# Two cross-attention layers on one core: the layer norm of x1 on another engine, and new orders for every engine

## Chip, core and metric

The kernel runs on one core of one Trainium2 chip. The metric is the device time of one execution in microseconds (us), the median of several runs. A core has TensorE (PE in the profile, its weight loads PEld), VectorE (DVE), ScalarE (ACT), GpSimd (POOL) and SyncE (SP), each with its own queue of instructions that runs in order; semaphores join them.

## What is computed

x and ctx are 16 matrices of 64 x 256. All is in float32. Layer 0 attends over the 256 columns, layer 1 over the 64 rows with 16 heads, and a feed-forward of width 1024 follows:

```
# layer 0, per batch: y = ctx, C = 64, N = 256
energy    = (w_qk y)^T (w_qk x)                       # 256 x 256
attention = softmax(energy, axis=-1)
attention = attention / (1e-7 + attention.sum(axis=1))
x_r       = relu(w_t (x - (w_v x + b_v) attention) + b_t)
x1        = x + x_r
# layer 1, rows of x1 against rows of ctx, D = 256, 16 heads of 16
q = layer_norm(x1, ln1) @ q_w + q_b;  k = ctx @ k_w + k_b;  v = ctx @ v_w + v_b
hidden = softmax(q k^T / 4) v @ cproj_w + cproj_b + x1
out    = hidden + gelu(layer_norm(hidden, ln2) @ fc_w + fc_b) @ proj_w + proj_b
```

## The kernel before

Two batches make a pair, 128 rows on the 128 partitions, so there are eight pairs n = 0 to 7. There is no loop over the engines' work: each engine's program is a list of calls, written out by hand (GpSimd lines 388 to 404, ScalarE 533 to 559, VectorE 760 to 803, TensorE 1049 to 1102). Each call waits for the semaphores of its inputs. In TensorE's list stand further waits between the calls: they keep a call from writing to one of the eight PSUM banks before its last reader is done. Which bank a result lies in is given by tables (lines 210 to 219).

**Layer 0.** quad(n) (line 899) makes u of pair n-1 (make_u), the energy of pair n-1, w_t x of pair n-3 (wtx) and gx of pair n, which is the Gram matrix w_qk^T w_qk times x. VectorE moves gx and u out of PSUM (evict_gx, evict_u, lines 621 and 625) and takes the maxima of the energy (energy_max, 639); ScalarE takes exponentials with row sums (energy_exp, 457); VectorE inverts the sums, GpSimd scales u by them (scale_u, 340). mix(n) (909) multiplies u and attention, and gives the column sums too. ScalarE inverts those by a logarithm and an exponential (colsum_ln, colsum_inv), VectorE ends the pair: mix_normed, relu_in, residual, mean and variance (lines 649 to 668 and 596). GpSimd makes 1/std (x1_inverse_std, 320). Then comes x1_norm (line 670, on VectorE), and TensorE transposes its result xn (turn_x1, 928), ScalarE puts the weights of the norm to it (norm_weight, 478). xn has two buffers.

**Layer 1.** make_queries (963) are plain float32 products, which TensorE runs in four passes. Keys, values and feed-forward are split in a high and a low fp32r part and made in three products each (make_keys, make_values, fc, project). scores(n) (972) fills four banks, SCORES_BANK[n] and the three behind it. VectorE takes their maxima (scores_max, 676) and subtracts them (scores_shifted, 682, two halves), ScalarE takes exponentials, VectorE sums, GpSimd multiplies by the inverse (probs_normed, 371). turn_probs, heads, cproj and turn_hidden follow. The pairs go through the feed-forward two at a time: 32 calls fc(k), each followed by a gelu on ScalarE and by split_high and split_low on VectorE, and eight calls project(n).

**First steps.** TensorE starts with keep_warm(4), float32 products of ones, and nudge, bf16 products of ones. fill(2) and make_gx(0, True) add idle tiles (820 to 828), products of ones on parts of the array that are free. evict_gram, evict_vec0, evict_wt, evict_gx(0) and evict_wtv is VectorE's order there. Loads are issued by SP, ScalarE and GpSimd; the ctx rows of pairs 2 and 3, which turn_ctx(0, 1) turns, are two transfers (load_swapped(sp, 2), line 265).

## Time and profile before

| | before |
|---|---|
| median of 3 runs | 145.91 us (145.55 to 146.47) |
| profiled execution | 145.45 us, span 143.4 us |
| TensorE busy | 136.2 us, 95% of the span |
| VectorE, ScalarE, GpSimd busy | 107.0, 100.8, 82.9 us |
| quad(3) starts, scores(0) starts, fc(0) starts | 14.7, 44.0, 83.0 us |
| a quad, a mix, make_keys (one of four) | 1.45, 1.87, 1.5 us |
| one make_queries, a turn_ctx or turn_probs, a turn_x1 | 0.98, 0.44, 0.22 us |
| scores, heads, cproj, one fc, one project | 0.73, 0.6, 0.76, 0.71, 2.8 us |

The span reaches from the first to the last instruction of the program; 2.05 us of the profiled time lie around it. The durations of TensorE's steps are those from the start of one step to the start of the next where nothing is waited for. A matmul's end is modelled and overlaps what follows, so 95% busy isn't 95% of the peak.

### The profile page before, as it was taken

The numbers are of one execution on the slowest core, as the hardware profiler recorded it, in microseconds if no ns is written. First come the engines' busy times: TensorE is split into PE (matmuls) and PEld (weight loads), VectorE is DVE, ScalarE is ACT, GpSimd is POOL, SyncE is SP. The second block draws the span as 40 slices with busy tenths as digits, with TensorE's granted clock in tenths as the row PEclk, the third lists the DMA queues.
The fourth block names the chain that finished last, engine by engine and source line by source line (L and its number), as shares of the span: only waits on it lengthen the run. The fifth ranks groups of instructions, "written<-read, shape, count | busy, mean of one in ns | idle before, by whom it ended". The sixth has DMA issues, their size and how long they took to land.

```text
span 143.4 us, 4529 instructions
## 1 busy us (share of the span) xinstructions
PE 136.2 (95%) x1705; PEld 110.0 (77%) x1705; DVE 107.0 (75%) x284; ACT 100.8 (70%) x252; POOL 82.9 (58%) x143
## 2 busy tenths in 40 slices
PE   7889999999999989999879999999999999999992
PEld 6655656677766657678657797889998999999992
DVE  1458899758999998999998999885638515892621
ACT  1948667988799669759999889999586656560300
POOL 7307877787799686866798766894770532000000
PEclk9999999999999999999999999999999999999999
DMA  3799720040302200200000000000110011001111
GB/s 83 197 258 281 199 107 2 6 147 2 73 5 73 73 5 0 78 2 5 2 0 5 5 0 0 5 0 5 39 37 5 0 37 39 5 0 37 37 39 38
DMA packets 6681, 6.91 MB, mean 48 GB/s; under 512 B 942, under 2 KB 6084, under 8 KB 6660
## 3 DMA queue, kind: packets, MB, share of 16 engines
q1 hardware_dynamic: 6052, 5.96, 13.9%
q0 software_dynamic: 160, 0.26, 1.0%
q10 hardware_dynamic: 448, 0.39, 1.0%
q8 instruction: 14, 0.23, 0.7%
q14 instruction: 7, 0.06, 0.1%
HBM read 5.57 MB, written 1.05 MB: 46 GB/s over the span
## 4 chain that ended last, share of the span: by engine, by line
PE 72%; ACT 10%; DVE 6%; issue 3%; DVEq 0%; ACTq 0%
PE psum L808 65%; PE psum L996 5%; ACT att L464 4%; ACT vals L449 2%; DVE smax L678 2%; DVE nmax L642 1%; PE psum L1020 1%; ACT x1T L413 1%; DVE psums L698 1%; ACT probs L492 1%; ACT prT L499 1%; DVE uext L634 1%; ACT hidf L413 0%; DVE probs L688 0%; PE psum L931 0%
## 5 line engine op out<-in xcount | busy, mean ns | idle before, releaser
L529 ACT ACTIVATE ys<-psum,vec 128x256 f32<-128x256 f32 x32 | 14.6, 474 | 11.8 <-PE psum L808 10.0
L464 ACT ACTIVATE att<-psum,nmax 128x256 f32<-128x256 f32 x32 | 14.9, 474 | 8.0 <-DVE nmax L642 7.9
L374 POOL TENSOR_TENSOR probs<-probs,pinv 128x512 f32<-128x512 f32 x16 | 16.8, 1055 | 6.1 <-DVE pinv L703 5.9
L808 PE MATMUL psum<-hidT_hi,wfc_hi 128*128 128x256 f32 x64 | 19.6, 306 | 0.0
L808 PE MATMUL psum<-wpj_hi,ff_hi 128*128 128x256 f32 x64 | 18.3, 285 | 0.0
L346 POOL TENSOR_SCALAR us<-uext,rinv 128x128 f32<-128x128 f32 x32 | 13.1, 425 | 8.3 <-DVE uext L634 5.1
L808 PE MATMUL psum<-hidT_hi,wfc_lo 128*128 128x256 f32 x64 | 17.9, 279 | 0.0
L808 PE MATMUL psum<-hidT_lo,wfc_hi 128*128 128x256 f32 x64 | 17.9, 279 | 0.0
L808 PE MATMUL psum<-wpj_lo,ff_hi 128*128 128x256 f32 x64 | 17.8, 278 | 0.0
L808 PE MATMUL psum<-wpj_hi,ff_lo 128*128 128x256 f32 x64 | 17.8, 278 | 0.0
L808 PE MATMUL psum<-att,us 128*64 128x256 f32 x128 | 15.6, 385 | 0.0
L745 DVE CAST ff_hi<-ys 128x256 fp32r<-128x256 f32 x32 | 9.8, 312 | 6.8 <-ACT ys L529 6.6
L642 DVE TENSOR_REDUCE nmax<-psum 128x2 f32<-128x512 f32 x16 | 10.7, 684 | 4.4 <-PE psum L808 4.3
L750 DVE TENSOR_TENSOR ff_lo<-ys,ff_hi 128x256 fp32r<-128x256 f32 x32 | 13.1, 421 | 0.7
L808 PEld LDWEIGHTS psum<-att,us 128*64 128x64 f32 x128 | 8.5, 136 | 5.7 <-issue 1.5
L808 PEld LDWEIGHTS psum<-hidT_hi,wfc_hi 128*128 128x128 f32 x64 | 12.0, 188 | 0.8 <-POOL hidT_lo L384 0.2
L756 DVE TENSOR_TENSOR rows<-psum,rows 128x256 f32<-128x256 f32 x8 | 3.4, 424 | 12.2 <-PE psum L808 12.2
L808 PEld LDWEIGHTS psum<-wpj_hi,ff_lo 128*128 128x128 f32 x64 | 12.1, 189 | 0.0
L808 PEld LDWEIGHTS psum<-wpj_hi,ff_hi 128*128 128x128 f32 x64 | 12.0, 188 | 0.1
L808 PEld LDWEIGHTS psum<-hidT_lo,wfc_hi 128*128 128x128 f32 x64 | 12.0, 188 | 0.1
L808 PEld LDWEIGHTS psum<-wpj_lo,ff_hi 128*128 128x128 f32 x64 | 12.0, 188 | 0.0
L808 PEld LDWEIGHTS psum<-hidT_hi,wfc_lo 128*128 128x128 f32 x64 | 12.0, 188 | 0.0
(124 smaller groups left out, 386.0 us busy)
## 6 DMA issues: line engine op xcount, KB each, us to landing
wstage<-in_L_xattn_fc_w_dram SPq DMA_DIRECT2D x4, 256.0 KB, 4.3
wstage<-in_L_xattn_proj_w_dram SPq DMA_DIRECT2D x4, 256.0 KB, 2.7
out_dram<-rows SPq DMA_DIRECT2D x8, 128.0 KB, 1.7
ys<-in_ctx_dram SPq DMA_DIRECT2D x2, 256.0 KB, 5.1
...
rows<-in_x_dram ACTq DMA_DIRECT2D x2, 128.0 KB, 2.5
...
ys<-in_ctx_dram SPq DMA_DIRECT2D x2, 128.0 KB, 3.3
```

The source lines that it names most:

```text
L346: pool.tensor_scalar(us[:, n % 2, e, j, :], uext[:, n % 2, j, e * C:e * C + P], rinv[:, n % 2, e, j:j + 1], 1.0, ALU.mult, ALU.mult).then_ ...
L374: pool.tensor_tensor(half, half, pinv[:, n % 2, HEAD_HALVES[i]].unsqueeze(2).broadcast_to([P, H // 2, C]), ALU.mult).then_inc(S["probs_rea ...
L449: act.copy(vals[b * C:(b + 1) * C, n:n + 2, e, :, b * HD:(b + 1) * HD], src[:, :, :, b, :]).then_inc(S["values_ready"], 1)
L464: act.activation(att[:, n % 2, e, j, :], halfbank(ENERGY_BANK[n][e], j), ACT.Exp, bias=nmax[:, n % 2, e, j:j + 1], accum_out=rsum[:, n % 2 ...
L529: act.activation(act_ff[:, k % 2, 0:width], psum[:, FC_BANK[k], 0:width], ACT.Gelu_apprx_tanh, bias=col(FC_B + k % M)).then_inc(S["gelu_re ...
L642: dve.tensor_reduce(nmax[:, n % 2, e, :], bank(ENERGY_BANK[n][e]).rearrange("p (j m) -> p j m", j=2), AX.X, ALU.max, negate=True).then_inc ...
L678: dve.tensor_reduce(smax[:].rearrange("p (j i) -> p j i", j=J), scores_ps(n).rearrange("p j (i k) -> p j i k", k=C), AX.X, ALU.max).then_i ...
L745: dve.tensor_copy(ff[0][:, m, cols], src).then_inc(S["ff_hi"], 1)
L750: dve.tensor_tensor(ff[1][:, m, cols], src, ff[0][:, m, cols].bitcast(F32), ALU.subtract).then_inc(S["ff_lo"], 1)
L756: dve.tensor_tensor(rows[:, n, :], halfbank(PROJECT_BANK[n], 0), rows[:, n, :], ALU.add).then_inc(S["out_ready"], 1)
L808: return pe.matmul(dst, lhsT, rhs, start=start, stop=stop)
L996: ins = pe.transpose(psum[:, PROBST_BANK[n][i], k * P:(k + 1) * P], probs[:, n % 2, at:at + P], ident[:])
```

## The change

- x1_norm(n) goes from VectorE's list to GpSimd's, behind x1_inverse_std(n). Its wait, inputs and output are the same.
- smax, the maxima of the scores, gets two buffers, and scores_max(n) waits for the shifts of pair n-2.
- The first steps are new: keep_warm(6), more nudges, no idle tiles, gx(0) ahead of the two transposes, and on VectorE evict_gx(0) ahead of evict_vec0 and evict_wt.
- The lists of all four engines and the tables of banks are laid out anew. All calls other than those named stay, as often as before and with the same operands. In TensorE's list make_keys, make_values, fc and project come behind another kind of call 25 times, before 22 times. The scores of all pairs lie in banks 0 to 3.
- SP's list of loads is as it was. On GpSimd load_biases() stands behind scale_u(1, 0) and x_plus_bias(0).

```diff
-        smax = sb("smax", [P, H])
+        smax = sb("smax", [P, 2, H])
...
-        TURN_BANK, SCORES_BANK, VEC_BANK = [1, 5, 2, 3, 7, 7, 5, 4], [4, 0, 0, 0, 0, 0, 0, 0], 2
+        TURN_BANK, SCORES_BANK, VEC_BANK = [5, 2, 4, 7, 5, 0, 7, 4], [0, 0, 0, 0, 0, 0, 0, 0], 7
...
+            def x1_norm(n):
+                wait(pool, "x1_rstd", n + 1)
+                wait(pool, "x1_turned", n - 1)
+                pool.tensor_scalar(xn[:, n % 2, :], rows[:, n, :], mv["x1"][:, n % 2, 0:1], rstd["x1"][:, n % 2, :],
+                                   ALU.subtract, ALU.mult).then_inc(S["x1_normed"], 1)
...
+            scale_u(0, 0); scale_u(0, 1); weight_low("k"); scale_u(1, 0); x_plus_bias(0); load_biases()
+            scale_u(1, 1); scale_u(2, 0); scale_u(2, 1); x1_inverse_std(0); x1_norm(0); x_plus_bias(1)
+            x_plus_bias(2); scale_u(3, 0); x1_inverse_std(1); x1_norm(1); scale_u(3, 1); low_part(0)
+            x1_plus_bias(0); x_plus_bias(3); scale_u(4, 0); weight_low("v"); low_part(1); scale_u(4, 1)
+            x1_inverse_std(2); x1_norm(2); x1_inverse_std(3); x1_norm(3); x1_plus_bias(1); scale_u(5, 0)
...
-            def x1_norm(n):
-                wait(dve, "x1_rstd", n + 1)
-                wait(dve, "x1_turned", n - 1)
-                dve.tensor_scalar(xn[:, n % 2, :], rows[:, n, :], mv["x1"][:, n % 2, 0:1], rstd["x1"][:, n % 2, :],
-                                  ALU.subtract, ALU.mult).then_inc(S["x1_normed"], 1)
-
             def scores_max(n):
                 wait(dve, "scores_made", n + 1)
-                dve.tensor_reduce(smax[:].rearrange("p (j i) -> p j i", j=J),
+                wait(dve, "scores_shifted", 2 * (n - 1))
+                dve.tensor_reduce(smax[:, n % 2, :].rearrange("p (j i) -> p j i", j=J),
                                   scores_ps(n).rearrange("p j (i k) -> p j i k", k=C), AX.X,
                                   ALU.max).then_inc(S["scores_max"], 1)
 
@@ -687,7 +689,7 @@
                 k = HEAD_HALVES[i]
                 dve.tensor_tensor(probs[:, n % 2, i * BANK:(i + 1) * BANK].rearrange("p (j i k) -> p j i k", j=2, k=C),
                                   scores_ps(n)[:, 2 * i:2 * i + 2].rearrange("p j (i k) -> p j i k", k=C),
...
+            evict_gram(); evict_gx(0); evict_vec0(); evict_wt(); evict_wtv(); energy_max(0, 0); evict_wtbv()
+            energy_max(0, 1); evict_gx(1); evict_u(0); rowsum_inv(0, 0); rowsum_inv(0, 1); ctx_low(0, 0)
+            ctx_low(0, 1); energy_max(1, 0); evict_gx(2); evict_u(1); weight_high("k"); energy_max(1, 1)
+            mix_normed(0); rowsum_inv(1, 0); energy_max(2, 0); relu_in(0); rowsum_inv(1, 1); evict_u(2)
+            evict_gx(3); energy_max(2, 1); evict_vec(); rowsum_inv(2, 0); key_biases(); residual(0)
+            rowsum_inv(2, 1); x1_mean_var(0); evict_u(3); weight_high("v"); evict_gx(4); energy_max(3, 0)
+            energy_max(3, 1); mix_normed(1); relu_in(1); residual(1); rowsum_inv(3, 0); x1_mean_var(1)
+            high_part(0); rowsum_inv(3, 1); energy_max(4, 0); mix_normed(2); mask_rows(); relu_in(2)
+            evict_gx(5); evict_u(4); residual(2); rowsum_inv(4, 0); high_part(1); energy_max(4, 1)
+            x1_mean_var(2); energy_max(5, 0); rowsum_inv(4, 1); evict_gx(6); mix_normed(3); relu_in(3)
+            evict_u(5); high_part(2); energy_max(5, 1); residual(3); x1_mean_var(3); scores_max(0)
+            scores_shifted(0, 0); scores_shifted(0, 1); rowsum_inv(5, 0); high_part(3); rowsum_inv(5, 1)
+            sum_of_probs(0, 0); mix_normed(4); energy_max(6, 0); inverse_of_sum(0, 0); energy_max(6, 1)
+            relu_in(4); rowsum_inv(6, 0); evict_gx(7); evict_u(6); sum_of_probs(0, 1); rowsum_inv(6, 1)
+            high_part(4); inverse_of_sum(0, 1); residual(4); ctx_low(1, 0); x1_mean_var(4); mix_normed(5)
+            energy_max(7, 0); relu_in(5); ctx_low(1, 1); energy_max(7, 1); evict_u(7); rowsum_inv(7, 0)
+            high_part(5); residual(5); x1_mean_var(5); scores_max(1); scores_shifted(1, 0); scores_shifted(1, 1)
...
-            def idle_tile(bank_, e, c, cols):
-                mm(psum[rows_of(c), bank_, 0:cols], ones[rows_of(e), 0:C],
-                   ones[rows_of(e), 0:cols] if cols <= P else ones[rows_of(e), :].unsqueeze(1).broadcast_to([C, cols // P, P]))
-
-            def fill(k):
-                for _ in range(k):
-                    for e in range(2):
-                        idle_tile(WARM, e, e, P)
-                        idle_tile(SETUP_GRAM, e, 1 - e, P)
...
-            def make_gx(n, filled=False):
+            def make_gx(n):
                 if n == 0:
                     pe.wait_ge(gram_ready, 1)
                 landed(pe, x_loaded, n)
                 for e in range(2):
-                    if filled:
-                        idle_tile(WARM, e, e, D)
                     ins = mm(psum[rows_of(1 - e), GX_BANK[n], 0:D], gram[rows_of(e), :], rows[rows_of(e), n, :])
...
-            keep_warm(4); nudge(2); make_gram(); nudge(3); pe.wait_ge(gram_ready, 1); turn_vec0(); turn_wt()
-            make_gx(0, True); make_wtv(); fill(2); energy(0); pe.wait_ge(bv_ready, 1); make_wtbv(); quad(1)
-            turn_ctx(0, 0); wait(pe, "u_ready", 1); wait(pe, "gx_ready", 2); quad(2); wait(pe, "ctx_lo", 1)
-            mix(0); wait(pe, "u_ready", 2); wait(pe, "gx_ready", 3); quad(3); wait(pe, "energy_exp", 8)
...
+            keep_warm(6); make_gram(); nudge(3); make_gx(0); pe.wait_ge(ident_ready, 1); turn_vec0(); turn_wt()
+            nudge(2); make_wtv(); nudge(2); energy(0); make_wtbv(); quad(1); pe.wait_ge(wtbv_ready, 1)
+            turn_ctx(0, 0); turn_ctx(0, 1); wait(pe, "u_ready", 1); wait(pe, "gx_ready", 2); quad(2)
+            wait(pe, "ctx_lo", 1); mix(0); wait(pe, "u_ready", 2); wait(pe, "gx_ready", 3)
+            wait(pe, "ctx_lo", 2); quad(3); wait(pe, "mix_normed", 1); make_keys(0, 0); turn_vec()
+            wait(pe, "gx_ready", 4); wait(pe, "u_ready", 3); wait(pe, "relu_in", 1); quad(4)
+            wait(pe, "energy_exp", 12); mix(1); wait(pe, "keys_ready", 2); mix(2); wait(pe, "mix_normed", 2)
+            turn_x1(0); wait(pe, "relu_in", 2); wait(pe, "gx_ready", 5); wait(pe, "u_ready", 4); quad(5)
+            wait(pe, "energy_exp", 16); make_keys(0, 1); turn_x1(1); wait(pe, "x1t_ready", 2); mix(3)
+            wait(pe, "x1t_ready", 4); wait(pe, "u_ready", 5); wait(pe, "gx_ready", 6); wait(pe, "relu_in", 3)
+            quad(6); wait(pe, "keys_ready", 4); make_queries(0, 0); wait(pe, "energy_exp", 20)
+            make_queries(0, 1); wait(pe, "mix_normed", 4); make_values(0, 0); wait(pe, "u_ready", 6)
+            wait(pe, "relu_in", 4); wait(pe, "gx_ready", 7); scores(0); mix(4); wait(pe, "values_ready", 4)
+            turn_ctx(1, 0); wait(pe, "energy_exp", 24); turn_x1(2); turn_x1(3); wait(pe, "scores_shifted", 2)
+            quad(7); make_queries(1, 0); wait(pe, "mix_normed", 5); make_values(0, 1)
+            wait(pe, "queries_ready", 3); mix(5); wait(pe, "energy_exp", 28); wait(pe, "u_ready", 7)
+            wait(pe, "gx_ready", 8); wait(pe, "relu_in", 5); quad(8); turn_ctx(1, 1); wait(pe, "ctx_lo", 3)
+            make_queries(1, 1); wait(pe, "values_ready", 8); turn_probs(0, 0); wait(pe, "mix_normed", 6); mix(6)
+            wait(pe, "energy_exp", 32); wait(pe, "u_ready", 8); wait(pe, "ctx_lo", 4); wait(pe, "relu_in", 6)
+            scores(1); wait(pe, "probst_ready", 1); turn_probs(0, 1); wait(pe, "queries_ready", 4); turn_x1(4)
+            make_keys(1, 0); heads(0); wait(pe, "scores_shifted", 4); scores(2); wait(pe, "mix_normed", 7)
+            wtx(6); wait(pe, "heads_ready", 2); mix(7); wait(pe, "keys_ready", 6); cproj(0)
+            wait(pe, "scores_shifted", 6); turn_x1(5); turn_probs(1, 0); wait(pe, "relu_in", 7)
...
+            wait(pe, "hidden_ready", 3); heads(3); wait(pe, "scores_shifted", 12); scores(6)
+            wait(pe, "hidf_ready", 4); turn_probs(4, 1); cproj(3); fc(0); wait(pe, "probst_ready", 9); fc(1)
+            wait(pe, "hidden_ready", 4); fc(2); wait(pe, "gelu_ready", 1); fc(3); wait(pe, "gelu_ready", 2)
+            turn_probs(5, 0); wait(pe, "scores_shifted", 14); scores(7); wait(pe, "gelu_ready", 3); heads(4)
...
+            wait(pe, "gelu_ready", 29); fc(31); wait(pe, "gelu_ready", 30); project(5)
+            wait(pe, "gelu_ready", 31); project(6); wait(pe, "out_ready", 6); project(7)
```

## Rows read from the trace of the kernel before

**Rows 1.** Two stretches: length, busy us (x instructions) of PE, PEld, DVE, ACT, POOL

```profile
20.00:90.00 70.00, 67.68 (x1003) 49.07 (x1000) 64.78 (x160) 58.52 (x155) 54.78 (x90) 1.00 0.08 25
110.00:120.00 10.00, 10.00 (x86) 9.89 (x84) 4.48 (x13) 5.72 (x14) 4.23 (x7) 1.00 0.08 28
```

**Rows 2.** The chain that ended last, its last long piece (start, us, what)

```profile
115.23 25.58 PE psum L808 x216
```

**Rows 3.** Timeline of TensorE, 40 to 76 us: matmuls after an idle time

```profile
44.02 0.32 PE L808 MATMUL psum<-maskrow,select 32*64 32x256 bf16 x8 [0.21 <-ACT att L464]
...
52.21 0.66 PE L996 MATMUL psum<-ident,probs 128*128 128x128 f32 x4 [0.64 <-DVE uext L634]
...
70.81 0.63 PE L996 MATMUL psum<-ident,probs 128*128 128x128 f32 x4 [0.36 <-POOL probs L374]
71.72 0.41 PE L931 MATMUL psum<-ident,xn 128*128 128x128 f32 x2 [0.28 <-DVE xn L673]
...
73.85 0.44 PE L1020 MATMUL psum<-ident,hn 128*128 128x128 f32 x2 [0.64 <-ACT hn L510]
```

**Rows 4.** Timeline of TensorE and of the load queue, first 12 us

```profile
4.62 1.29 SPq L255 DMA_DIRECT2D ys<-in_ctx_dram  x2
...
6.75 1.62 PE L808 MATMUL psum<-gx,ys 64*64 64x256 f32 x16
...
9.79 0.66 PE L939 MATMUL psum<-ident,ys 128*128 128x128 f32 x4
...
11.10 0.46 PE L808 MATMUL psum<-wtvT,rows 64*64 64x64 f32 x16 [0.65 <-DVE uext L634]
...
11.38 1.05 PE L808 MATMUL psum<-gx,ys 64*64 64x256 f32 x16
```

**Rows 5.** Groups of instructions (x count, busy us, mean ns, idle before)

```profile
L464 ACT ACTIVATE att<-psum,nmax 128x256 f32<-128x256 f32 x32 | 14.9, 474 | 8.0 <-DVE nmax L642 7.9
...
L642 DVE TENSOR_REDUCE nmax<-psum 128x2 f32<-128x512 f32 x16 | 10.7, 684 | 4.4 <-PE psum L808 4.3
L688 DVE TENSOR_TENSOR probs<-psum,smax 128x512 f32<-128x512 f32 x16 | 10.3, 683 | 0.1
...
L678 DVE TENSOR_REDUCE smax<-psum 128x16 f32<-128x1024 f32 x8 | 9.7, 1216 | 1.1 <-PE psum L808 1.0
...
L464 ACT ACTIVATION_READ_ACCUMULATOR att<-psum,nmax 128x1 f32 x32 | 6.5, 202 | 0.0
...
L673 DVE TENSOR_SCALAR xn<-rows,x_mv,x_rstd_t 128x256 f32<-128x256 f32 x8 | 4.9, 627 | 0.6 <-POOL x_rstd_t L317 0.5
...
L360 POOL TENSOR_SCALAR xplus<-rows,vec 128x256 f32<-128x256 f32 x8 | 3.8, 476 | 3.4 <-DVE rows L667 1.9 <-DVE vec L585 1.2
...
L653 DVE TENSOR_TENSOR mixn<-psum,csinv 128x256 f32<-128x256 f32 x8 | 3.3, 413 | 0.7 <-ACT csinv L476 0.6
```

**Rows 6.** Timelines of VectorE and of GpSimd, 20 to 50 us

```profile
26.38 1.35 DVE L673 TENSOR_SCALAR xn<-rows,x_mv,x_rstd_t 128x256 f32<-128x256 f32 x1 [0.45 <-POOL x_rstd_t L317]
...
38.47 0.40 DVE L673 TENSOR_SCALAR xn<-rows,x_mv,x_rstd_t 128x256 f32<-128x256 f32 x1
...
43.31 1.03 DVE L667 SCALAR_TENSOR_TENSOR rows<-rin,neg_bt,xplus 128x256 f32<-128x256 f32 x1
...
26.32 1.27 POOL L338 TENSOR_TENSOR wfc_lo<-wstage,wfc_hi 128x512 fp32r<-128x512 f32 x1
...
42.66 1.40 POOL L369 TENSOR_TENSOR rows<-rows,cproj_b 128x256 f32<-128x256 f32 x2
```

**Rows 7.** The page's DMA issues (KB each, us to landing)

```profile
ys<-in_ctx_dram SPq DMA_DIRECT2D x2, 128.0 KB, 3.3
```

**Rows 8.** Timeline of TensorE: a mix, and the start of an fp32r block

```profile
46.71 1.95 PE L808 MATMUL psum<-att,us 128*64 128x256 f32 x16
...
64.32 0.36 PE L808 MATMUL psum<-ff_hi 128*128 128x256 f32 x1
64.52 0.28 PE L808 MATMUL psum<-ff_lo,ff_hi 128*128 128x256 f32 x1
```

More of the change, by code:

```diff
@@ L558, in _ @@
[L558 to L559 removed]
+            evict_ctx(0, 1); energy_exp(1, 0); colsum_ln(0); colsum_inv(0); energy_exp(1, 1); energy_exp(2, 0)
+            energy_exp(2, 1); evict_keys(0, 0); colsum_ln(1); colsum_inv(1); energy_exp(3, 0); colsum_ln(2)
+            energy_exp(3, 1); colsum_inv(2); zero_vals(3); norm_weight(0); energy_exp(4, 0); norm_weight(1)
@@ L1054, in _ @@
-            wait(pe, "u_ready", 3); wait(pe, "relu_in", 1); wait(pe, "gx_ready", 4); quad(4)
-            wait(pe, "ctx_lo", 2); mix(2); wait(pe, "mix_normed", 2); make_keys(0, 0); wait(pe, "gx_ready", 5)
-            wait(pe, "u_ready", 4); wait(pe, "relu_in", 2); turn_x1(0); turn_vec(); wait(pe, "energy_exp", 16)
-            make_keys(0, 1); mix(3); wait(pe, "keys_ready", 2); turn_x1(1); wait(pe, "x1t_ready", 2)
-            wait(pe, "mix_normed", 3); quad(5); make_queries(0, 0); wait(pe, "keys_ready", 4)
@@ L1059, in _ @@
-            make_queries(0, 1); wait(pe, "mix_normed", 4); make_values(0, 0); wait(pe, "queries_ready", 2)
-            wait(pe, "energy_exp", 20); quad(6); mix(4); wait(pe, "values_ready", 4); make_values(0, 1)
-            wait(pe, "energy_exp", 24); turn_x1(2); wait(pe, "u_ready", 6); wait(pe, "gx_ready", 7); quad(7)
-            wait(pe, "ctx_lo", 3); turn_x1(3); wait(pe, "x1t_ready", 6); turn_ctx(1, 1)
-            wait(pe, "mix_normed", 5); mix(5); wait(pe, "energy_exp", 28); wait(pe, "relu_in", 5)
@@ L1064, in _ @@
-            wait(pe, "gx_ready", 8); wait(pe, "u_ready", 7); wait(pe, "values_ready", 8); scores(0)
-            make_queries(1, 0); make_queries(1, 1); wait(pe, "mix_normed", 6); mix(6); wait(pe, "ctx_lo", 4)
-            wait(pe, "scores_shifted", 2); wait(pe, "queries_ready", 4); quad(8); wtx(6); wtx(7); turn_x1(4)
-            wait(pe, "u_ready", 8); wait(pe, "relu_in", 6); turn_probs(0, 0); make_keys(1, 0)
-            wait(pe, "x1t_ready", 10); turn_probs(0, 1); wait(pe, "energy_exp", 32); make_keys(1, 1)
@@ L1069, in _ @@
-            wait(pe, "keys_ready", 6); wait(pe, "probst_ready", 1); wait(pe, "mix_normed", 7); scores(1)
-            heads(0); wait(pe, "relu_in", 7); mix(7); wait(pe, "heads_ready", 2); turn_x1(5)
-            wait(pe, "keys_ready", 8); cproj(0); wait(pe, "scores_shifted", 4); scores(2); make_queries(2, 0)
-            wait(pe, "hidden_ready", 1); make_queries(2, 1); wait(pe, "mix_normed", 8); turn_probs(1, 0)
-            wait(pe, "queries_ready", 5); turn_probs(1, 1); wait(pe, "queries_ready", 6); make_values(1, 0)
@@ new lines, in _ @@
+            make_values(1, 0); wait(pe, "hidden_ready", 1); make_queries(2, 0); wait(pe, "probst_ready", 3)
+            scores(3); turn_probs(1, 1); wait(pe, "values_ready", 12); make_queries(2, 1)
+            wait(pe, "queries_ready", 5); make_keys(1, 1); wait(pe, "mix_normed", 8); turn_hidden(0)
+            wait(pe, "queries_ready", 6); wtx(7); heads(1); wait(pe, "scores_shifted", 8); scores(4)
+            wait(pe, "heads_ready", 4); turn_probs(2, 0); wait(pe, "relu_in", 8); turn_x1(6); turn_probs(2, 1)
@@ new lines, in _ @@
+            wait(pe, "hidf_ready", 2); make_values(1, 1); wait(pe, "probst_ready", 6); turn_x1(7); cproj(1)
+            wait(pe, "x1t_ready", 14); heads(2); wait(pe, "scores_shifted", 10); scores(5)
+            wait(pe, "hidden_ready", 2); make_queries(3, 0); wait(pe, "values_ready", 16); turn_probs(3, 0)
+            cproj(2); wait(pe, "queries_ready", 7); turn_probs(3, 1); make_queries(3, 1)
+            wait(pe, "probst_ready", 7); turn_probs(4, 0); wait(pe, "probst_ready", 8); turn_hidden(1)
```

214 lines of the change are left out of this document (87 added, 127 removed).

## The prediction

> **What bounds the kernel now.** The page's busy times (table above) only say who may be the bound, so read the stretches first [rows 1]: from 20 to 90 us TensorE is busy for 67.7 of 70 and VectorE for 64.8, and from 110 to 120 us TensorE is full while VectorE has 4.5 of 10. The chain that ended last closes with 25.58 us of uninterrupted matmuls [rows 2]. So TensorE's own work bounds the kernel. An order can win only what TensorE idles; it can't shorten a matmul.
>
> Next read that idle time, in TensorE's timeline. Behind 13 us there are five larger gaps, all between 43 and 74 us, together 0.21 + 0.64 + 0.36 + 0.28 + 0.64 = 2.13 us [rows 3]; two are ended by VectorE, two by ScalarE and one by GpSimd. Ahead of quad(2) stands one of 0.65 [rows 4], and near 19 us one of some 0.1. Everything that an order can give back once TensorE has started is therefore about 2.9 us, 2%. What it can lose has no such bound: that asymmetry shapes the forecast.
>
> **x1_norm to GpSimd.** VectorE loses 8 x 627 ns = 5.0 us [rows 5]. The quiet duration is 0.40 [rows 6]; the rest of the mean is collisions, of which one stands for two (the other, 1.23, at 49.6): the norm at 26.38 us took 1.35 and runs exactly beside a GpSimd tensor_tensor at 26.32 of 1.27 [rows 6]. GpSimd gets 8 instructions that the trace doesn't show there. Nearest is x_plus_bias, one 128x256 tensor and a pointer scalar, 476 ns [rows 5]; above it the two-tensor x1_plus_bias, two of them in 1.40 [rows 6]. I take 0.48, as the form is the same: 3.8 us of work (3.8 to 5.6) where GpSimd has 70 - 54.8 = 15.2 us free [rows 1]. It costs nothing on the path as long as the normalised pair is there when turn_x1 wants it, because rstd is made on GpSimd just before and a hop to VectorE falls away. If that cover goes, a late norm holds turn_x1, behind it norm_weight, make_queries and scores.
>
> VectorE's two-tensor instructions are held too: a residual took 1.03 at 43.31 beside a GpSimd tensor_tensor [rows 6]. The Trainium skill (GPSIMD Engine Reference, "8. Key points") says that GpSimd shares its SBUF interfaces with VectorE and contends with VectorE instructions in a two-port mode or with two SBUF inputs. By that rule the move ends the norm's own collisions and may make new ones for GpSimd; the trace agrees with its first half.
>
> **Two buffers for the maxima.** In the new VectorE order every scores_max(n+1) still stands behind scores_shifted(n, 1), so one buffer would do. The new wait names an instruction two pairs back on the same engine. Cost and gain 0.
>
> **First steps.** Warm-up grows from 4 + 5 to 6 + 7 products and both sorts of idle tiles go. gx(0) now comes right behind the Gram matrix, but VectorE evicts gx(0) (0.41) and the vectors ahead of wtT, and make_wtv, which waits for wtT, stands ahead of energy(0). What gx wins, wtT loses. I take 0, with -0.5 and +0.3 as bounds (gx eviction earlier by a full 0.5, or wtT later by 0.4 less what the missing tiles free). turn_ctx(0, 1), four transposes of 0.11 each, moves into the 0.65 gap ahead of quad(2): -0.44 (the same four in turn_ctx(0, 0) take 0.66 to the end of the last, which drains beside what follows) [rows 4]. Its data are there: the two transfers issued from 4.62 on take 3.3 us to land, and the second is issued at about 5.3, so about 8.6 [rows 4, 7].
>
> **All orders up to 35 us.** I laid the new VectorE queue down with the durations of [rows 5] and of the table. From quad(3) (14.7) to quad(4) VectorE must do two energy maxima, mix_normed, relu_in, evict_u, evict_gx and reciprocals: 2 x 0.68 + 4 x 0.41 + 0.3 = 3.3 us, so quad(4) can start at some 18.1. TensorE has quad(3) 1.45, make_keys(0, 0) 1.5, which can't start before its low weights at about 16.0 (weight_high("k") now ends behind evict_u(1) at 14.7, then 1.27 on GpSimd, as the tensor_tensor in [rows 6]), and turn_vec 0.2: ready at 17.8, a wait of 0.3. The next, at turn_x1(0) and quad(5), where mix_normed(1) now stands behind two more maxima, costs 0.4. Sum +0.7 (0 to 1.5), less the 0.12 lost near 19 us. In this stretch there was nothing to win.
>
> **Orders from 35 to 83 us.** scores(0) comes earlier, ahead of mix(4); the softmax chain gets a head start of 8 us of matmul work (two mixes, a quad, make_values). All five gaps of [rows 3] lose their place: -2.13. Two waits are new. (a) quad(7) waits for scores_shifted 2, as its banks 0 to 3 hold the scores: 1.22 + 2 x 0.68 = 2.6 us of VectorE [rows 5] against mix(4) 1.87 (1.95 with its drain [rows 8]) and eight transposes 0.9, the first of which wait for make_values' eviction: 0.3. Behind it in TensorE's queue wait make_queries(1, 0), mix(5) and all of quad(8). (b) scores(1) waits for energy_exp 32. Behind quad(8) VectorE has mix_normed(5), two maxima, relu_in and ctx_low, 3 x 0.68 + 2 x 0.41 = 2.9, then ScalarE two exponentials of 0.47 + 0.20 each, 1.35 [rows 5]: 4.2. TensorE covers it with turn_ctx 0.44, make_queries 0.98, turn_probs 0.44 and mix(6) 1.87 = 3.7; as VectorE comes to it up to 0.8 late, I take 0.9 (0.5 to 1.3). Sum -2.13 + 1.2 = -0.93; bounds -2.13 and, if each of the five gaps is replaced by its like, +1.2. What bounds this stretch is VectorE's order: 64.8 of 70 us busy before [rows 1], about 60 after, so small waits remain.
>
> **The rest.** The feed-forward's 384 fp32r products keep their pace, 86 in 10 us or 0.12 each [rows 1]. The new order changes from four-pass to fp32r products 25 times, not 22; the first step of such a block is 0.20 [rows 8], so 0.08 at least, and I take 3 x 0.1 = +0.3. hidden(3) now stands ahead of fc(2), and heads and cproj of pairs 6 and 7 come among fc(14) to fc(20). VectorE has the room there [rows 1]: 0, up to +1.0. The three last projections stay last, with two of them behind each other as before.
>
> **Sum.** -0.44 - 0.12 + 0.7 - 0.93 + 0.3 = -0.5 us. The profiled execution took 145.45 (span 143.4), so 144.95; the median of the runs shown is 0.46 above it, 145.91, and by it 145.4.
>
> **Rivals.** (1) VectorE's relief pays in full: no new wait, -0.56 - 2.13 + 0.3 = -2.4, 143.5. For it: 5 us off the queue that ended two of five gaps, and the earlier scores. Against it: both waits (a) and (b) follow from the order itself. 0.32. (2) The softmax and energy chain on VectorE becomes the bound at scores(1). Every us that energy_exp(7, 1) comes later is a us for TensorE, since nothing behind scores(1) may pass it. It decides from a wait of about 2.9 us there (0.9 + the 2.0 from -0.5 to +1.46), and with 3.1 gives 147.6. For it: scores_max(0) and its shifts, 2.6 us, now stand ahead of pair 6's maxima. Against it: TensorE isn't ahead by so much. 0.13. (3) TensorE runs at its lower level for longer, as the idle tiles are gone. The granted clock is 1.00 in all rows, but the first products go at half pace: energy(0) took 1.62 us behind the fills, energy(1) 1.05 [rows 4]. If the rate rises only at quad(2), quad(1)'s 0.85 and eight transposes' 0.9 double: 1.75 more, 147.2. Against it: six keep-warm products run through without a gap to the Gram matrix. 0.08, half of it over the limit. The Trainium skill (TensorE: Matmul & The Clock Gate, "Part 1: The HAM clock gate") says that the throttled rate is the default and activity releases it; by that rule the fills' loss speaks for this rival and the longer keep_warm against it, and the trace agrees in that the rate rose behind dense matmuls. (4) The forecast: small waits take the place of small gaps. 0.47.
>
> **Chances and range.** A measurement of this kernel can tell about 1% (1.5 us) from no change. Faster by more: 0.32 (1). Slower by more: 0.13 + 0.04 + 0.02 for the tail's waits = 0.19. Within: 0.49. The range goes from 143.3, a little under (1), to 147.5, just over (3) and up to (2). The likeliest case alone would be 144.4 to 146.6.
>
> **What would show it.** No gap at turn_x1 ended by VectorE, and 8 norms on GpSimd of 0.45 to 0.75; quad(2) at 11.1 +- 0.3; scores(0) near 36 us with a gap ahead of quad(7); a gap of about 1 us ahead of scores(1); fc(0) at 82 to 84 us (83.0 before) and no gap behind 95. Wrong would be: fc(0) before 81.5 (rival 1) or behind 85 (rival 2), a gap in the last 30 us, or first products at half pace beyond 9 us (rival 3).

## The result and the profile after

The kernel after takes 146.76 us in the median of 20 runs (144.62 to 150.13), the kernel before, run in turn with it, 146.2 (145.03 to 148.09); the ratio is 0.9937, 95% interval 0.9909 to 0.9966. By the 1% that was named ahead, no change; by the interval, a little faster. Run again, later: 0.9918 (0.9877 to 0.9959). The ratios leave out executions over 1.5% above the kernel's fastest, while the medians hold all 20, so that the median after lies above the median before although the ratio is under 1; what makes such executions long is told under rival 3 below.

The profile below is of the second series: 144.70 us, span 143.0, beside 145.45 and 143.4 before. First the page's busy times and two lines of its 40 slices, then two stretches with the columns of [rows 1].

```profile
PE 134.6 (94%) x1691; PEld 110.6 (77%) x1691; DVE 107.2 (75%) x276; ACT 100.6 (70%) x252; POOL 92.8 (65%) x151
...
PE   7899999679989999999989999999999999999992
...
POOL 7103898899899999989699794248896073440000
```

```profile
20.00:90.00 70.00, 66.17 (x996) 49.36 (x996) 61.33 (x149) 58.65 (x154) 62.34 (x95) 1.00 0.10 27
110.00:120.00 10.00, 10.00 (x109) 9.66 (x108) 7.48 (x23) 5.67 (x13) 4.04 (x8) 1.00 0.08 29
```

From 20 to 90 us VectorE fell from 64.8 to 61.3 us and GpSimd rose from 54.8 to 62.3 [rows 1], and TensorE is busy 1.5 us less than before, though the stretch holds about the same work (996 matmuls recorded, 1003 before). GpSimd, not VectorE, is now the fullest helper there. What TensorE waited for (sum, times, longest; two waits of 0.2 for ScalarE follow):

```profile
PE psum L920 <- POOL xn L333: 2.3, 3, 1.2
PE psum L809 <- POOL ones L298: 1.0, 1, 1.0
PE psum L809 <- POOL us L352: 1.0, 2, 0.7
PE psum L809 <- DVE wtT L584: 0.7, 1, 0.7
```

The wait for ones is the program's start. Of the others, 3.3 us are GpSimd's, and VectorE ends one wait, in the first steps. TensorE's timeline puts them in place, and GpSimd's shows what was late:

```profile
28.31 0.44 PE L920 MATMUL psum<-ident,xn 128*128 128x128 f32 x2 [1.20 <-POOL xn L333]
29.47 1.95 PE L809 MATMUL psum<-att,us 128*64 128x256 f32 x16 [0.72 <-POOL us L352]
...
40.54 0.44 PE L920 MATMUL psum<-ident,xn 128*128 128x128 f32 x2 [0.68 <-POOL xn L333]
...
52.56 0.32 PE L809 MATMUL psum<-maskrow,select 32*64 32x256 bf16 x8
...
73.49 0.41 PE L920 MATMUL psum<-ident,xn 128*128 128x128 f32 x2 [0.40 <-POOL xn L333]
```

```profile
25.80 0.19 POOL L313 TENSOR_SCALAR x_vareps_t<-x_mv 128x1 f32<-128x1 f32 x1
26.08 0.85 POOL L317 TENSOR_TENSOR x_rstd_t<-x_vareps_t,half_power 128x1 f32<-128x1 f32 x1
27.03 1.22 POOL L333 TENSOR_SCALAR xn<-rows,x_mv,x_rstd_t 128x256 f32<-128x256 f32 x1
28.34 0.98 POOL L352 TENSOR_SCALAR us<-uext,rinv 128x128 f32<-128x128 f32 x2
```

turn_x1(1) could have begun at 27.1; it waits 1.20 for a norm that runs from 27.03 to 28.25, and the scale_u pair behind it in GpSimd's queue, 28.34 to 29.32, then holds mix(3) for another 0.72. One late norm is paid twice. The chain that ended last closes as before: matmuls without a break to the end, in place of [rows 2]'s 25.58 us.

```profile
123.16 17.21 PE psum L809 x144
```

Starts of TensorE's steps in the two traces (us):

| | before | after |
|---|---|---|
| quad(2), quad(3) | 11.10, 14.65 | 10.87, 14.57 |
| scores(0), scores(1) | 44.02, 56.23 | 36.38, 52.56 |
| fc(0) | 83.03 | 82.91 |
| last product of the last step | 140.52 | 140.08 |

Up to fc(0) the change gives 0.12 us, behind it 0.32.

### The profile page after: what moved, and what is told of

Read it like the earlier page. It is cut to its first block, busy times and chain, and to the rows that moved or that the text cites. A ratio compares the mean times of both kernels' runs of the same rounds, so it can differ in the third digit from the quotient of the medians.

```text
span 148.3 us, 4508 instructions
## 1 busy us (share of the span) xinstructions
PE 140.9 (95%) x1691; PEld 113.5 (77%) x1691; DVE 107.2 (72%) x276; ACT 100.9 (68%) x252; POOL 93.1 (63%) x151
## 3 DMA queue, kind: packets, MB, share of 16 engines
HBM read 5.57 MB, written 1.05 MB: 45 GB/s over the span
## 4 chain that ended last, share of the span: by engine, by line
PE 76%; POOL 10%; DVE 6%; issue 4%; ACT 1%; DVEq 0%; POOLq 0%
PE psum L809 70%; PE psum L985 3%; POOL xn L333 2%; POOL probs L380 2%; PE psum L928 2%; POOL us L352 2%; DVE rows L674 2%; ACT att L471 1%; PE psum L1009 1%; DVE nmax L649 1%; DVE ff_lo L723 1%; PE psum L920 1%; POOL x_rstd_t L317 1%; POOL wpj_lo L344 1%; POOL rows L375 0%
## 5 line engine op out<-in xcount | busy, mean ns | idle before, releaser
L352 POOL TENSOR_SCALAR us<-uext,rinv 128x128 f32<-128x128 f32 x32 | 12.4, 401 | 11.5 <-DVE rinv L654 11.2
L747 DVE CAST ff_hi<-ys 128x256 fp32r<-128x256 f32 x32 | 11.7, 366 | 9.8 <-ACT ys L536 9.7
L809 PE MATMUL psum<-att,us 128*64 128x256 f32 x128 | 17.0, 414 | 0.9 <-POOL us L352 0.9
L752 DVE TENSOR_TENSOR ff_lo<-ys,ff_hi 128x256 fp32r<-128x256 f32 x32 | 15.5, 499 | 0.5
L809 PEld LDWEIGHTS psum<-att,us 128*64 128x64 f32 x128 | 9.7, 147 | 6.9 <-issue 2.4
L390 POOL TENSOR_TENSOR hidT_lo<-hidf,hidT_hi 128x256 fp32r<-128x256 f32 x8 | 6.3, 793 | 10.4 <-ACT hidT_hi L529 10.4
```

The costliest lines, as they stand in the source:

```text
L352: pool.tensor_scalar(us[:, n % 2, e, j, :], uext[:, n % 2, j, e * C:e * C + P], rinv[:, n % 2, e, j:j + 1], 1.0, ALU.mult, ALU.mult).then_ ...
L390: pool.tensor_tensor(hidT[1][:, :, cols], hidf[:], hidT[0][:, :, cols].bitcast(F32), ALU.subtract).then_inc(S["hid_lo"], 1)
L747: dve.tensor_copy(ff[0][:, m, cols], src).then_inc(S["ff_hi"], 1)
L752: dve.tensor_tensor(ff[1][:, m, cols], src, ff[0][:, m, cols].bitcast(F32), ALU.subtract).then_inc(S["ff_lo"], 1)
L809: return pe.matmul(dst, lhsT, rhs, start=start, stop=stop)
```

## The experiments

All ratios are to the kernel before, run in turn on the same chip, with their 95% intervals. The theory after the result: x1_norm on GpSimd isn't 0.48 us but 1.22, and this size, through GpSimd's queue, eats what the orders win. The rivals: the orders win nothing by themselves; or VectorE's relief is worth nothing.

**The kernel after once more, and with the old first steps** (keep_warm(4), both sorts of idle tiles, VectorE's old order of evictions; TensorE's first line of calls is shown):

```diff
-            keep_warm(6); make_gram(); nudge(3); make_gx(0); pe.wait_ge(ident_ready, 1); turn_vec0(); turn_wt()
+            keep_warm(4); nudge(2); make_gram(); nudge(3); pe.wait_ge(gram_ready, 1); turn_vec0(); turn_wt()
```

> The changed kernel once more, unchanged, for a trace of its usual execution and as the yardstick of the other runs. If the forecast's working holds: 0.3 to 0.8% under the kernel before; in its trace TensorE's gaps between 43 and 74 us are gone and gaps of about 0.3 and 0.9 us stand ahead of quad(7) and of scores(1), fc(0) starts at 82 to 84 us. If instead VectorE's relief pays in full and the first steps give it back: fc(0) at or before 82, and the products up to about 18 us at half pace, energy(1) with 1.9 us instead of 1.05.

> The changed kernel with the first steps of the kernel before put back: keep_warm(4), the idle tiles beside gx(0) and ahead of energy(0), and evict_gx(0) behind the vectors and wtT on VectorE. All else as changed. If the first steps are worth nothing (forecast: 0, bounds -0.5 to +0.3 us): same time as the changed kernel within 0.3%. If the missing idle tiles keep TensorE at its lower level (rival 3): 1 to 2 us faster than the changed kernel, and the products from 8 us on at full pace. If the new first steps gain on their own: 0.5 us slower.

0.9918 (0.9877 to 0.9959) and 0.9937 (0.9903 to 0.9972): the intervals overlap nearly whole, and fc(0) starts at 82.91 and 82.89. The first steps are worth nothing where the start is short, as forecast. Over all twelve executions a side the old ones are ahead by 0.7 us in the median (145.17 against 145.87), for a reason told under rival 3 below.

**The norm back on VectorE, in the new orders; and the norm alone on GpSimd, in the old ones.**

```diff
-            x_plus_bias(2); scale_u(3, 0); x1_inverse_std(1); x1_norm(1); scale_u(3, 1); low_part(0)
+            x_plus_bias(2); scale_u(3, 0); x1_inverse_std(1); scale_u(3, 1); low_part(0)
```

(and so for all eight, with the norms on VectorE behind evict_gx(4), mix_normed(2), mix_normed(3), scores_max(0), energy_max(7, 0), scores_max(1), high_part(6) and scores_max(4); the second kernel is the kernel before with the norm moved behind each x1_inverse_std.)

> The changed kernel with x1_norm back on VectorE, each call where its inputs are ready by the order (behind evict_gx(4), mix_normed(2), mix_normed(3), scores_max(0), energy_max(7, 0), scores_max(1), high_part(6), scores_max(4)); all else as changed. If the move to GpSimd is what lets the new orders be tight: VectorE has 8 times 0.40 to 1.3 us more, 1 to 3 us slower than the changed kernel. If the gain is the orders' alone: within 0.5 us of it. If GpSimd was the late one: faster by 0.5 us or more, since a wait of TensorE for xn goes.

> The kernel before with one edit: x1_norm(n) on GpSimd, right behind x1_inverse_std(n). All orders as before. If VectorE's queue is what TensorE waited for: 0.5 to 1.5 us faster than before. If the gaps were of the order's making and not of VectorE's load: same, within 0.5 us. If GpSimd's queue, in which everything behind the norm now comes 0.48 us later, holds scale_u and probs_normed: 0.5 to 1.5 us slower.

1.0246 (1.0186 to 1.0307) and 1.0143 (1.0091 to 1.0194). Either half of the change alone makes the kernel slower. TensorE's waits with the norm back on VectorE:

```profile
PE psum L1009 <- DVE mixn L654: 2.0, 1, 2.0
PE psum L809 <- DVE uext L635: 1.6, 1, 1.6
PE psum L809 <- ACT att L465: 1.4, 1, 1.4
```

The three stand ahead of turn_hidden(0), scores(0) and scores(1). The last is the place that rival 2 named, and a wait exists there once VectorE has the 5 us back, but of 1.4 us and as one of three. Behind the one of 2.0 the granted clock is 0.66 of 2.4 GHz from 71 to 76 us, so part of this loss is TensorE at 1.2 GHz. The eight places on VectorE are my choice; others weren't tried. With the norm alone on GpSimd:

```profile
PE psum L996 <- POOL probs L380: 1.9, 3, 1.0
PE psum L808 <- POOL us L352: 1.2, 2, 0.7
...
PE psum L931 <- POOL xn L333: 1.0, 1, 1.0
```

4.1 us of waits for GpSimd, only 1.0 of them for the norm itself: the rest is for what stands in the same queue, probabilities above all. The next pair of runs tests whether the norm's duration is behind them.

**A norm with one operand less**, in the new orders and in the old:

```diff
-                pool.tensor_scalar(xn[:, n % 2, :], rows[:, n, :], mv["x1"][:, n % 2, 0:1], rstd["x1"][:, n % 2, :],
-                                   ALU.subtract, ALU.mult).then_inc(S["x1_normed"], 1)
+                pool.tensor_scalar(xn[:, n % 2, :], rows[:, n, :], rstd["x1"][:, n % 2, :], 1.0, ALU.mult,
+                                   ALU.mult).then_inc(S["x1_normed"], 1)
```

> The kernel after, with x1_norm on GpSimd taking one pointer operand: the mean is left out, xn = x times rstd, so the output differs; everything else, orders included, is the same. Theory A (my forecast mis-sized one term: the norm took 1.22 us where I took 0.48, because of its two pointer operands, and the rest of the working stands): a norm takes 0.45 to 0.55, the 2.3 us that TensorE waits for GpSimd's norm and the 1.0 us that it waits for GpSimd's scale of u go, waits of 0.3 ahead of quad(7) and about 0.9 ahead of scores(1) appear instead, fc(0) at 81 to 82, and the time is 1.5 to 2 us under the kernel after, ratio to the kernel before 0.98 to 0.985. Theory B (the mis-sized term hid that nothing else waits): all 3.3 us come back, fc(0) near 80, ratio 0.970 to 0.975. Theory C (a norm costs 1.22 whatever its operands, or TensorE is bound otherwise): a norm stays over 1 us, ratio as the kernel after, 0.99 to 1.0.

> The kernel before, orders as they were, with x1_norm on GpSimd right behind x1_inverse_std and with the mean left out (xn = x times rstd, so the output differs). With the full norm there the kernel was 1.4% slower than before. If the duration of the norm was the whole loss: a norm at 0.5 us, no wait of TensorE for GpSimd over 0.5 us in all, and a ratio to the kernel before of 0.985 to 1.0. If it is the norm's place in GpSimd's queue (everything behind it waits for rstd, which comes from ScalarE), the waits for GpSimd stay over 2 us in all and the ratio stays over 1.008.

0.9710 (0.9662 to 0.9757) and 0.9891 (0.9859 to 0.9923). The line of the norm (x count, duration in ns least/median/most):

```profile
L333 POOL TENSOR_SCALAR xn<-rows,x_rstd_t x8: 477/482/483, 25.2 to 73.0; 128x256 f32<-128x256 f32 x8
```

The three forms of the norm in both orders:

| norm | old orders | new orders |
|---|---|---|
| on VectorE, 0.63 us | 1 (the kernel before) | 1.0246 |
| on GpSimd, 1.22 us | 1.0143 | 0.9918 (the kernel after) |
| on GpSimd, 0.48 us | 0.9891 | 0.9710 |

The size of the norm is worth 2.1% in the new orders (0.9918 to 0.9710) and 2.5% in the old; the first steps and new orders win 1.8 and 2.3% with the norm on GpSimd, and cost 2.5% with it on VectorE. So "the orders win nothing" falls, and with a norm of the forecast size the forecast's own time would have been wrong by over 2%. Theory B has the time right: the ratio lies in its range. Its "nothing else waits" is too strong, for in this run's trace one wait for VectorE does appear, ahead of scores(2):

```profile
58.10 0.32 PE L809 MATMUL psum<-maskrow,select 32*64 32x256 bf16 x8 [1.05 <-DVE probs L690]
```

Two of VectorE's instructions just before it were slow there: a cast took 1.32 us and a residual 0.95 (0.40 and 0.48 in the last experiment below) while GpSimd ran two tensor_tensors. (This trace is of an execution with a long start, which shifts all times by some 3 us.) In the old orders the short norm leaves 0.9 us of waits for GpSimd where the long one had 4.1, so its duration was behind them. The bracket in the expectation of that run, that rstd comes from ScalarE, is wrong: GpSimd makes it.

**Which part of the norm costs.** Two instructions of one pointer operand each:

```diff
+                pool.tensor_scalar(xn[:, n % 2, :], rows[:, n, :], mv["x1"][:, n % 2, 0:1], 1.0, ALU.subtract,
+                                   ALU.mult).then_inc(S["x1_centred"], 1)
+                wait(pool, "x1_centred", n + 1)
+                pool.tensor_scalar(xn[:, n % 2, :], xn[:, n % 2, :], rstd["x1"][:, n % 2, :], 1.0, ALU.mult,
+                                   ALU.mult).then_inc(S["x1_normed"], 1)
```

> The kernel after, with x1_norm on GpSimd as two instructions of one pointer operand each: subtract the mean, then multiply by rstd. Same output. If the second pointer operand is what makes the norm 1.22 us, the two take about 0.48 each, 0.96 to 1.1 together, and the time falls by 0.3 to 0.8 us against the kernel after. If the subtraction is what costs, the first takes about 1 us and the two 1.5, and the time is 0.5 to 1 us above the kernel after.

1.0280 (1.0226 to 1.0333), worse than either expectation. The groups:

```profile
L333 POOL TENSOR_SCALAR xn<-rows,x_mv 128x256 f32<-128x256 f32 x8 | 9.4, 1179 | 0.7
...
L336 POOL TENSOR_SCALAR xn<-xn,x_rstd_t 128x256 f32<-128x256 f32 x8 | 4.2, 519 | 0.8
```

The subtraction alone is as dear as the whole norm; a second operand is not what costs. By the ratios the time grew by 5.3 us. TensorE's waits for the norm are 5.0 us in all, 2.3 in the kernel after, and behind the longest TensorE ran at half pace for a while, as its timeline and three stretches show (granted clock, the column behind POOL's busy time, 1.00, 0.66, 1.00):

```profile
42.81 0.44 PE L923 MATMUL psum<-ident,xn 128*128 128x128 f32 x2 [1.91 <-POOL xn L336]
...
43.66 1.93 PE L812 MATMUL psum<-gx,ys 64*64 64x256 f32 x16
```

```profile
36.00:43.00 7.00, 5.09 (x77) 3.73 (x75) 5.69 (x13) 5.07 (x17) 6.28 (x11) 1.00 0.12 37
43.00:48.00 5.00, 5.00 (x51) 3.25 (x51) 2.11 (x5) 2.02 (x6) 5.00 (x9) 0.66 0.20 56
48.00:53.00 5.00, 5.00 (x66) 3.41 (x65) 3.82 (x12) 4.45 (x16) 3.78 (x7) 1.00 0.17 52
```

Behind an idle time of 1.91 us energy products that take 1.05 elsewhere took 1.93, and the granted clock fell to 0.66 of 2.4 GHz over these 5 us, a stretch at 1.2 GHz within it.

**Two norms on VectorE**, behind relu_in(2) and scores_shifted(0, 1), six on GpSimd:

> The kernel after, with two of the eight norms (x1_norm(1) behind relu_in(2), x1_norm(3) behind scores_shifted(0, 1)) back on VectorE, the six others on GpSimd. Same output. Theory of the GpSimd queue: TensorE's wait of 1.2 us at turn_x1(1), of 0.72 ahead of mix(3) and of 0.68 ahead of turn_x1(3) go, 2.6 us less waiting, of which VectorE's 0.4 to 1.1 us each give back half: 1 to 2 us under the kernel after, ratio to the kernel before 0.978 to 0.988. Rival (VectorE's order in this stretch is as full as GpSimd's): waits for VectorE of the same size appear at quad(3), quad(4) or make_keys, ratio 0.99 to 1.0.

0.9771 (0.9716 to 0.9826), inside the first expectation's time; fc(0) starts at 80.88. At the place of the two gaps of 1.20 and 0.72 there is now one, and mix(3) follows at once:

```profile
27.52 0.44 PE L926 MATMUL psum<-ident,xn 128*128 128x128 f32 x2 [0.49 <-DVE xn L680]
27.89 1.95 PE L815 MATMUL psum<-att,us 128*64 128x256 f32 x16
```

**The norm as multiply and add**, and the same with the old first steps:

```diff
+                pool.tensor_scalar(x1_shift[:, n % 2, :], mv["x1"][:, n % 2, 0:1], rstd["x1"][:, n % 2, :], -1.0, ALU.mult,
+                                   ALU.mult).then_inc(S["x1_shift"], 1)
+                wait(pool, "x1_shift", n + 1)
+                pool.tensor_scalar(xn[:, n % 2, :], rows[:, n, :], rstd["x1"][:, n % 2, :], x1_shift[:, n % 2, :],
+                                   ALU.mult, ALU.add).then_inc(S["x1_normed"], 1)
```

> The kernel after, with x1_norm on GpSimd written without a subtraction: a 128x1 instruction makes the shift, minus mean times rstd, as hidden_norm's does (0.26 us), and the norm is x times rstd plus shift, with two pointer operands, multiply and add. Same output. In the run with the norm as two one-pointer steps the subtraction alone took 1.15 us and the multiplication 0.48. If the subtraction with a pointer operand is what costs, the new norm takes 0.48 and 0.74 with its shift, and 8 x (1.22 - 0.74) = 3.8 us leave GpSimd: the wait at turn_x1(1) shrinks from 1.2 to 0.3 and the one ahead of mix(3) from 0.7 to 0, time 2 to 3 us under the kernel after, ratio to the kernel before 0.972 to 0.982. If two pointer operands cost too, the norm takes 0.8 to 1.2, the pair over 1.1, and the ratio stays at 0.99 or above.

> The same with the first steps of the kernel before (4 + 5 warm-up products, both sorts of idle tiles, its order of evictions). If the first steps are worth nothing, as between the kernel after with the one and with the other: the ratio is that of the run before it within 0.4%. If the longer warm-up or the early transposes of context help once GpSimd's waits are gone: 0.4 to 0.6 us slower than the run before it.

0.9816 (0.9750 to 0.9882) and 0.9847 (0.9801 to 0.9892), 0.3% apart; fc(0) at 81.51 and 82.01. The norm (its mean holds one of 1.03; the median is 0.552) and its shift:

```profile
L337 POOL TENSOR_SCALAR xn<-rows,x_rstd_t,x_shift 128x256 f32<-128x256 f32 x8 | 4.9, 612 | 0.8
...
L334 POOL TENSOR_SCALAR x_shift<-x_mv,x_rstd_t 128x1 f32<-128x1 f32 x8 | 2.1, 267 | 0.7
```

Two pointer operands with multiply and add take 0.55 us, two with subtract and multiply 1.22, one with subtract 1.15, one with multiply 0.48. So it isn't the number of operands. The slow forms share two things, the subtraction and the mean (x_mv) as a pointer operand; no run has one without the other on a tensor of this size, so that it is the subtraction is likely, not shown. In an instruction with two tensors, and no pointer, a subtraction costs no more than an addition (the kernel after):

```profile
L390 POOL TENSOR_TENSOR hidT_lo<-hidf,hidT_hi 128x256 fp32r<-128x256 f32 x8 | 6.3, 790 | 10.4 <-ACT hidT_hi L529 10.4
L385 POOL TENSOR_TENSOR rows<-rows,proj_b 128x256 f32<-128x256 f32 x8 | 6.2, 782 | 0.0
```

**One buffer for the maxima.**

```diff
-        smax = sb("smax", [P, 2, H])
+        smax = sb("smax", [P, H])
```

> The kernel after with one buffer for the maxima, as before, the rest as it is. Forecast: nothing waits on it, the time is that of the kernel after, ratio to the kernel before 0.99 to 0.996. Rival: scores_max waits for the shifts of the pair before and each of eight softmaxes loses some tenths, 0.5 to 2 us slower than the kernel after.

0.9865 (0.9799 to 0.9931), fc(0) at 82.90 against 82.91 of the kernel after. The second buffer gains nothing; the intervals overlap, so whether it costs a little is not settled.

**The two cures together**: old first steps, multiply and add, and only x1_norm(1) on VectorE.

```diff
-            x_plus_bias(2); scale_u(3, 0); x1_inverse_std(1); x1_norm(1); scale_u(3, 1); low_part(0)
+            x_plus_bias(2); scale_u(3, 0); x1_inverse_std(1); scale_u(3, 1); low_part(0)
...
-            high_part(0); rowsum_inv(3, 1); energy_max(4, 0); mix_normed(2); mask_rows(); relu_in(2)
+            high_part(0); rowsum_inv(3, 1); energy_max(4, 0); mix_normed(2); mask_rows(); relu_in(2); x1_norm(1)
```

> The kernel after with the first steps of before, the norm on GpSimd as multiply and add with its shift (seven of them), and x1_norm(1) on VectorE behind relu_in(2). Same output. At the second norm the run with multiply and add still showed TensorE waiting 0.58 us for GpSimd's norm and 0.95 us for ScalarE's eviction behind it; the run with norms 1 and 3 on VectorE showed 0.49 for VectorE there and nothing ahead of mix(3). If the waits follow from GpSimd's queue: 0.6 to 1.4 us under the run with multiply and add and the same first steps, 142.5 to 143.5 us, ratio to the kernel before 0.973 to 0.981. Rival: the norm on VectorE pushes energy maxima behind it later and quad(5) or quad(6) waits as much as was won, ratio 0.983 to 0.987.

142.21 us (141.74 to 142.67), ratio 0.9734 (0.9691 to 0.9777): the quickest kernel with the full computation by its median. TensorE's waits behind the first steps, and the stretch of [rows 1]:

```profile
PE psum L819 <- POOL us L356: 0.4, 1, 0.4
...
PE psum L942 <- POOL xn L337: 0.3, 1, 0.3
PE psum L819 <- ACT keys L424: 0.2, 1, 0.2
PE psum L942 <- DVE xn L684: 0.2, 1, 0.2
```

```profile
20.00:90.00 70.00, 68.65 (x1031) 51.73 (x1030) 65.22 (x160) 60.21 (x159) 59.56 (x102) 1.00 0.11 27
```

TensorE is busy for 68.65 us there, 67.68 before and 66.17 after; fc(0) starts at 80.26 and the last product at 137.58, 2.94 us before the kernel before's 140.52. Against the run with multiply and add and the same first steps (0.9847), the one norm on VectorE is worth 1.1%.

## Why the prediction was right, and where it was not

The forecast, no change to be told at 145.4 for a median of 145.91 (ratio 0.9965), stands beside a ratio of 0.9937 and a median of 146.76. In the traces the last product came 0.44 us earlier, where -0.5 was worked out. That the sum comes out is luck: its terms don't, and errors of 1 to 3 us cancelled. The median lies 1.4 us above the forecast, as ten of the 20 executions took over 2 us more than the quickest; by the traces below that is rival 3.

**x1_norm on GpSimd: the step that failed.** "I take 0.48, as the form is the same" was mis-sized. The three groups that answer to [rows 5]:

```profile
L333 POOL TENSOR_SCALAR xn<-rows,x_mv,x_rstd_t 128x256 f32<-128x256 f32 x8 | 9.9, 1241 | 0.6
...
L674 DVE SCALAR_TENSOR_TENSOR rows<-rin,neg_bt,xplus 128x256 f32<-128x256 f32 x8 | 4.9, 618 | 0.4 <-POOL xplus L366 0.3
...
L366 POOL TENSOR_SCALAR xplus<-rows,vec 128x256 f32<-128x256 f32 x8 | 3.8, 476 | 0.2
```

The norm is 1.22 us (1.215 to 1.397), 9.9 us in all instead of 3.8, and outside even the upper end of 5.6. The nearest row, x_plus_bias, has the same shape and one pointer operand, and is still 476 ns; but it adds where the norm subtracts. The stated price of a lost cover ("a late norm holds turn_x1") is what came true, three times: 1.20, 0.68 and 0.40 us. I held 15 us of free time on GpSimd for cover; near 27 us the queue had none: a pair of scales, the variance's two small instructions and the norm run back to back.

**VectorE's queue: over-priced.** The four waits forecast came to 1.9 us and show as 0.1. quad(4) starts at 18.01 (18.1 forecast) with no wait; at turn_x1(0) and quad(5) there is 0.06; quad(7) shows no wait for VectorE here or in the last experiment; ahead of scores(1), where 0.9 was taken, there is 0.08 (the small ones are differences between a start and the end before it). That GpSimd's waits gave VectorE time to catch up doesn't explain it: in the last experiment TensorE reaches scores(1) 2 us sooner, at 50.59, and waits 0.14. A wait of the forecast size does come in the run with the short norm, 1.05 ahead of scores(2), where two VectorE instructions ran at two to three times their usual duration. Whether such a wait appears depends on which instructions meet; no run here controls that.

**What an order can give back, 2.9 us,** was too low as a bound. Between two single traces the last kernel's last product comes 2.94 us earlier, which looks like a hit. But that trace still has 1.1 us of waits behind the first steps, and by its ratio the kernel is 3.9 us faster (3.3 to 4.5); the one with the short norm, whose TensorE does the same products, is faster by 4.2 (3.6 to 4.9). So "an order can win only what TensorE idles" failed. Rival 1, 143.5, was right in its direction, had the norm cost what the forecast took, and still 1.8 us too slow for that run (0.9710 of 145.91 is 141.7).

**First steps** 0: as forecast by the ratios, and 0.7 us lost in the median (rival 3). turn_ctx(0, 1) in the gap of [rows 4] brought quad(2) forward by 0.23, not 0.44. **Two buffers** 0: as forecast. **The tail** was to lose 0.3 by more changes to fp32r products and came out 0.32 shorter, with no waits behind fc(0) in either. That is too little to read: in the run with one buffer for the maxima, with the same calls of TensorE as the kernel after, the stretch from fc(0) to the last product is 56.31 us, against 57.17 there and 57.49 before. **The balance up to fc(0)** isn't closed by waits. From quad(3) to fc(0) TensorE makes the same calls in both kernels, but for turn_ctx(0, 1), about 0.45 us, which the change puts ahead of quad(2). Its gaps there add up to 2.4 us before and 3.9 after, so the stretch should be 1.0 longer; it is 68.38 before and 68.34 after. About 1 us is thus won in steps that follow each other without a wait, in a term that the forecast didn't have. What shortens them, no run shows. It may be by the same surplus that the quickest kernels beat the bound.

**Rival 2** (VectorE bounds at scores(1)) is refuted for this change. With the norm on VectorE its wait is there, 1.4 us, half of the 2.9 from which it was to decide, and two others are longer. **Rival 3** (TensorE at its lower level for longer) is the one that I priced at 1.75 us and 0.08, and it exists, at twice that price. Two executions of the same kernel; first the profile taken with the result, then the one above (start, length of TensorE's steps):

```profile
4.75 1.12 PE L809 MATMUL psum<-rows,gram 64*64 64x256 f32 x4
...
7.20 0.48 PE L809 MATMUL psum<-wtT,wv 64*64 64x64 f32 x4 [0.40 <-DVE wtT L584]
...
7.94 1.99 PE L809 MATMUL psum<-gx,ys 64*64 64x256 f32 x16
...
12.31 1.97 PE L928 MATMUL psum<-ident,ys 128*128 128x128 f32 x8
...
14.69 1.93 PE L809 MATMUL psum<-gx,ys 64*64 64x256 f32 x16
...
34.03 3.57 PE L809 MATMUL psum<-att,us 128*64 128x256 f32 x16 [0.73 <-POOL us L352]
```

```profile
4.75 0.77 PE L809 MATMUL psum<-rows,gram 64*64 64x256 f32 x4
...
6.85 0.33 PE L809 MATMUL psum<-wtT,wv 64*64 64x64 f32 x4 [0.70 <-DVE wtT L584]
...
7.33 1.09 PE L809 MATMUL psum<-gx,ys 64*64 64x256 f32 x16
...
11.15 1.05 PE L809 MATMUL psum<-gx,ys 64*64 64x256 f32 x16
```

energy(1) starts at 14.69 or at 11.15 and takes 1.93 or 1.05: the long start costs 3.5 us. Up to 4.75 us both executions show the same products at the same times and durations; then gx(0) takes 1.12 us in one and 0.77 in the other, so the rate rises there or doesn't. The first execution took 150.06 us; behind the gaps of 1.19 and 0.73 at the second norm, its mix(3) took 3.57 us instead of 1.95, and the granted clock is 0.58 from 34 to 38 us, another stretch at 1.2 GHz. The kernel after with a short start had the same gaps (1.20 and 0.72) and no such stretch.

With the old first steps the profiled executions of four kernels (before, the kernel after with the old first steps, multiply and add with them, and the last one) show the rate rise within energy(0), 1.62 to 1.90 us long, with energy(1) at 11.1 to 11.5; with the old orders and the norm on GpSimd, and the same first steps, energy(1) came at 12.4 and 13.0. With the new first steps the rate is full by energy(0), 1.09 us, in the profiles of six kernels, and half to 14 and 17 us in two.

The times of all runs say how often. More than 2 us above their kernel's fastest execution lie 28 of 68 executions with the new first steps and 20 of 124 with the old ones; for the kernel after with the one and the other it is 15 of 32 and 1 of 12. Three such executions were profiled, and each has a long start. So the new first steps make the long start more frequent, and the old ones with their idle tiles make it rarer but don't prevent it (4 of 12 with the one-operand norm in the old orders). Whether the idle tiles do this, or the shorter warm-up or the order, no run separates. The granted clock is 1.00 in both starts' rows from 0 to 20 us: it doesn't show this half pace, the durations do.

The Trainium skill (TensorE: Matmul & The Clock Gate, "Part 1: The HAM clock gate") has activity release the throttled rate. The traces agree in that the rate rose behind dense matmuls. Which of the two starts comes isn't told by what TensorE did before, the same in both, nor by its wait at the transposed weights, which comes later and is longer in the short start (0.70) than in the long one (0.40). On the norm, the Trainium skill (GPSIMD Engine Reference, "4.1 Engine selection") says that on GpSimd an operation with one input tensor runs at about line rate; 0.48 and 0.55 us, beside 0.40 for the norm on VectorE, agree roughly, 1.15 to 1.22 with a subtraction of the mean do not, and the measurement decides.
